# A vision block on one core: a softmax by tile of four images, other orders in the first pair and the last two groups, and a last part reached without a jump

## The chip, the cores and the metric

The kernel runs on one core of one Trainium2 chip. The core has TensorE (PE in the rows, its weight loads PEld), VectorE (DVE), ScalarE (ACT), GpSimd (POOL) and SyncE (SP), which here only starts transfers. The engines share SBUF and PSUM and meet through semaphores: each runs its own list of instructions in order and stops at a wait. The metric is the time of one execution on the device, in microseconds (us).

## The reference, cut to what matters

32 images become 25 patches each and one class token, 26 tokens of 192 numbers. Then come one attention (12 heads of 16), a second attention (12 query heads and 3 key heads of 64, with rotation), and a feed-forward part in which each token goes to 2 of 16 experts. All of it is in 32-bit floats.

```python
h = _L0_tok_ref(x, W, b)                                    # patches, one matmul of 768 x 192
h = concatenate([cls_tok, h], axis=1)
h = h + _L0_attn_ref(_layernorm(h), W_attn, b_attn, W_proj, b_proj)
# _L0_ffn_ref(_layernorm(h)):
h = x + attention(rms_norm(x, norm1_w), w_qkv, w_out)       # scores, causal, softmax(axis=-1), @ v
moe_in = rms_norm(h, norm2_w)
out = h + moe_ffn(moe_in, w_router, w_gate_up, w_down)      # top 2 of 16 experts for each token
```

## The kernel before

The 32 images lie in 8 tiles of 4 images (32 rows each, 26 of them real). Two tiles are a group; there are groups 0 to 3. For a group the first attention is cut into stages `a1` to `a8`, the second attention and the router's logits into `b1` to `b8`. Each engine has a function of the same name for what it does in a stage, and the order of the calls at the end of an engine's block is the order of its instructions. No scheduler is at work: the order is written out by hand.

- Start. SP loads patches 0, then the patch weights (`bcls` to `wpatch`), then patches 1 to 3. ACT loads the constants in two parts. TensorE runs 19 matmuls on zeros (L1605), the matmul of the embedding's bias (L1608), and then `patch`, 6 matmuls for each of tiles 0 to 3 (L1388).
- First pair. Groups 0 and 1 go through `a1` to `a8` side by side by the helper `lead`: both groups' stage, then the next stage. `a2` turns the normalised rows (L1367, copied by ACT L727), `a3` makes keys, values and queries (L1410, L1415, L1423; ACT copies L741, L732, L749; DVE spreads the keys, L1025), `a4` the scores (L1436) and the softmax, `a5` turns the probabilities (L1455, copied by L765 and L767), `a6` multiplies by the values (L1467; DVE L1044), `a7` turns (L1367, copied by L773), `a8` projects (L1482) and DVE adds the residual (L1055).
- Middle. For g = 0 and 1 the second attention of group g lies between stages of the first attention of group g + 2. `b1` turns, `b2` makes values (L1502) and five parts of keys and queries (L1518), which DVE multiplies by the rotation (L1077) and POOL adds (L612); `b3` the scores (L1535) and the softmax: `row_max` (L973), `less_max` (L979), ACT's exponential (L794), sums, reciprocals and the product (L991, L993, L1094), each of the two tiles' worth before ACT goes on; `b4` turns the probabilities (L1552; copies L803, L1107), `b5` multiplies by the values (L1568, L1574; copies L808, L1112), `b6` is the output projection (L1585) with DVE's sum (L1118) and the mean square, `b7` and `b8` the router.
- Last two groups. Groups 2 and 3 do `b1` to `b8` with nothing beside them but the routing of the first half of the tokens: `choose(0)` and `place(0)` on DVE, `ranks(0)` on PE.
- Experts. 16 steps on 112 gathered rows each, then steps for overflow. In this execution 2 overflow steps run (18 steps in all); the code holds 12, nested in `shared_tiles`: each step is inside `If(used > j)`, and what ends the part stands behind it in `If(used == j)`, so the way out of step 17 leads past the code of steps 18 to 27.
- `keep_busy` (L1378) is a run of matmuls whose results nobody reads. One written 32-bit matmul is two rows in the trace.

## Time and profile before

| | |
|---|---|
| median of 3 runs | 267.78 us (267.71 to 268.35) |
| the profiled execution, its own time | 267.6 us |
| its span, first to last instruction | 265.6 us |
| busy: PE, DVE, ACT, POOL | 232.0, 142.3, 91.1, 88.5 us |
| chain that ended last, by engine | PE 58%, DVE 14%, issue 12%, POOL 6%, DMA 5% |
| mean granted TensorE clock | 0.968 |

The span is what the profile covers; the run's own time is 2.0 us more. An engine's busy time is not its share of the end: what counts is the chain of work and waits that leads to the last instruction. In it PE has most, the rest is waits between engines.

### The profile page before, as it was taken

The numbers are of one execution on the slowest core, as the hardware profiler recorded it, in microseconds if no ns is written. First come the engines' busy times: TensorE is split into PE (matmuls) and PEld (weight loads), VectorE is DVE, ScalarE is ACT, GpSimd is POOL, SyncE is SP. The second block draws the span as 40 slices with busy tenths as digits, with TensorE's granted clock in tenths as the row PEclk, the third lists the DMA queues.
The fourth block names the chain that finished last, engine by engine and source line by source line (L and its number), as shares of the span: only waits on it lengthen the run. The fifth ranks groups of instructions, "written<-read, shape, count | busy, mean of one in ns | idle before, by whom it ended". The sixth has DMA issues, their size and how long they took to land.

```text
span 265.6 us, 5730 instructions
## 1 busy us (share of the span) xinstructions
PE 232.0 (87%) x2288; PEld 206.5 (78%) x2288; DVE 142.3 (54%) x377; ACT 91.1 (34%) x248; POOL 88.5 (33%) x95
## 2 busy tenths in 40 slices
PE   8988989799999899899899799997999999999500
PEld 8886888679887788779799789876898898984200
DVE  0057844787835788546874975452766232332105
ACT  0838662435533327441333222104333233322100
POOL 5026001265002492021743105027466455422110
PEclk9999999999999999799999999999999999999955
DMA  7703698005101015001000001437998699910135
GB/s 262 317 2 118 246 424 344 2 0 191 48 2 27 0 15 225 2 0 25 2 0 2 0 2 28 120 97 245 353 381 301 180 321 386 380 36 17 33 112 191
DMA packets 13378, 36.13 MB, mean 136 GB/s; under 512 B 1924, under 2 KB 6100, under 8 KB 13092
## 3 DMA queue, kind: packets, MB, share of 16 engines
q1 hardware_dynamic: 10420, 30.82, 32.2%
q0 software_dynamic: 1776, 3.25, 3.9%
q10 hardware_dynamic: 1152, 1.65, 1.7%
q8 instruction: 20, 0.33, 0.5%
q14 instruction: 10, 0.08, 0.1%
HBM read 32.13 MB, written 3.59 MB: 134 GB/s over the span
## 4 chain that ended last, share of the span: by engine, by line
PE 58%; DVE 14%; issue 12%; POOL 6%; DMA 5%; ACT 4%; POOLq 0%; SPq 0%; ACTq 0%; DVEq 0%
PE banks L1518 7%; PE banks L1585 6%; PE banks L1388 6%; PE banks L1726 5%; POOL parts L669 3%; PE banks L1535 3%; PE banks L1758 3%; PE banks L1605 3%; PE banks L1720 3%; PE banks L1410 2%; PE banks L1467 2%; PE banks L1415 2%; PE banks L1423 2%; PE banks L1367 2%; DMA patches<-parts 2%
## 5 line engine op out<-in xcount | busy, mean ns | idle before, releaser
L669 POOL DMA_INDIRECT parts<-front,entry_rows x18 | 19.0, 1058 | 32.1 <-DVE front L1317 31.8
L1518 PE MATMUL banks<-experts,front 96*96 96x208 f32 x160 | 29.5, 339 | 0.0
L1518 PEld LDWEIGHTS banks<-experts,front 96*96 96x96 f32 x160 | 25.7, 163 | 2.2 <-DVE logits L1131 0.3
L612 POOL TENSOR_TENSOR experts<-experts 96x416 f32<-96x416 f32 x20 | 21.2, 1068 | 17.8 <-DVE experts L1077 17.8
L1726 PE MATMUL banks<-probs_by_key,experts 128*128 128x112 f32 x192 | 25.5, 282 | 0.0
L1726 PEld LDWEIGHTS banks<-probs_by_key,experts 128*128 128x128 f32 x192 | 22.6, 191 | 1.7
L1077 DVE TENSOR_TENSOR experts<-banks,constants 96x416 f32<-96x416 f32 x40 | 21.3, 581 | 4.3 <-PE banks L1518 3.7
L566 POOL TENSOR_TENSOR rstd_a<-variance_a,constants 128x2 f32<-128x2 f32 (+1 forms) x8 | 6.9, 862 | 47.3 <-DVE variance_a L954 32.7
L663 POOL DMA_INDIRECT front<-moe_in,entry_rows x19 | 18.1, 953 | 11.9 <-issue 5.3
L1306 DVE TENSOR_TENSOR probs_by_key<-banks,probs_by_key 128x112 f32<-128x112 f32 x48 | 10.6, 269 | 20.4 <-ACT probs_by_key L898 17.7
L898 ACT ACTIVATE probs_by_key<-banks 128x112 f32<-128x112 f32 x48 | 11.4, 264 | 29.0 <-PE banks L1726 29.0
L1758 PE MATMUL banks<-experts,probs_by_key 128*112 128x192 f32 x96 | 18.4, 327 | 0.0
L1317 DVE TENSOR_SCALAR front<-banks,entry_gates 112x192 f32<-112x192 f32 (+1 forms) x18 | 7.5, 416 | 20.2 <-PE banks L1758 14.5
L1025 DVE TENSOR_TENSOR experts<-experts,constants 96x1248 f32<-96x1248 f32 x8 | 14.4, 1840 | 3.9 <-ACT experts L741 3.9
L1720 PE MATMUL banks<-probs_by_key,experts 64*128 64x112 f32 x192 | 14.8, 286 | 1.6 <-ACT probs_by_key L891 1.0
L1720 PEld LDWEIGHTS banks<-probs_by_key,experts 64*128 64x128 f32 x192 | 12.0, 187 | 5.3 <-issue 4.7
L1378 PE MATMUL banks<-constants 128*128 128x96 f32 x128 | 16.1, 277 | 0.0
L566 POOL TENSOR_TENSOR rstd_b<-variance_b,constants 128x2 f32<-128x2 f32 x4 | 2.8, 709 | 39.1 <-DVE variance_b L1120 39.1
L1378 PEld LDWEIGHTS banks<-constants 128*128 128x128 f32 x128 | 15.1, 192 | 0.4 <-issue 0.4
L1758 PEld LDWEIGHTS banks<-experts,probs_by_key 128*112 128x112 f32 x96 | 14.8, 176 | 0.2 <-issue 0.2
L1585 PE MATMUL banks<-front,attended 128*128 128x192 f32 x72 | 13.5, 346 | 0.2 <-DVE attended L1112 0.2
L1367 PE MATMUL banks<-constants,experts 128*96 128x128 f32 x64 | 10.5, 281 | 3.4 <-DVE experts L1077 1.7
(213 smaller groups left out, 445.7 us busy)
## 6 DMA issues: line engine op xcount, KB each, us to landing
experts<-wgu SPq DMA_DIRECT2D x16, 576.0 KB, 6.1
experts<-wgu SPq DMA_DIRECT2D x6, 768.0 KB, 6.1
experts<-wdn SPq DMA_DIRECT2D x16, 288.0 KB, 5.1
patches<-xp SPq DMA_DIRECT2D x6, 384.0 KB, 5.6
experts<-wdn SPq DMA_DIRECT2D x1, 2304.0 KB, 13.1
front<-fw SPq DMA_DIRECT2D x1, 1840.0 KB, 6.9
front<-fw SPq DMA_DIRECT2D x1, 776.0 KB, 9.0
attended<-xp SPq DMA_DIRECT2D x2, 384.0 KB, 7.7
```

The costliest lines, as they stand in the source:

```text
L612: pool.tensor_tensor(to, w.tmp[:, n % 2, :, 0], w.tmp[:, n % 2, :, 1], ALU.add).then_inc(rope_add, 1)
L663: pool.indirect_dma_start(xy[rows_of(j), j * D:j * D + D], None, moe_in, bass.IndirectOffsetOnAxis(ent_rows[rows_of(j), 0, j:j + 1], 0)).t ...
L669: pool.indirect_dma_start(parts, bass.IndirectOffsetOnAxis(ent_rows[rows_of(j), 1, j:j + 1], 0), xy[rows_of(j), j * D:j * D + D], None).th ...
L1077: last = dve.tensor_tensor(w.tmp[:, n % 2, m], eo, turn[:, m].unsqueeze(2).to_broadcast([C, 2, GI, S]), ALU.mult)
L1367: last = pe.transpose(bank[0:C, 256 * c + 128 * t:256 * c + 128 * t + 128], src[:, t, C * c:C * c + C], eye)
L1378: mm(bank[:, 0:96], eye, eye[:, 0:96], start=True, stop=True)
L1388: last = mm(bank[:, D * t:D * t + D], patches(n)[:, 128 * k:128 * k + 128], wpatch[:, k, :], start=(k == 0), stop=(k == PK - 1))
L1518: last = mm(w.ps[(2, 3, 0)[n % 3]][0:C, CT * e:CT * e + CT], wqk2[:, k, (n + 4) % 5, e, :], real(w.fTb, k), start=(k == 0), stop=(k == 1))
L1585: last = mm(w.ps[(3, 0)[t]][:, 0:D], w.ot2[:, k, t, :], wout[:, k, :], start=(k == 0), stop=(k == 5))
L1720: mm(banks[half][c][:, 0:TILE], big[rows, a + 2 * FF + 128 * c:a + 2 * FF + 128 * c + 128], xT[rows, 128 * half:128 * half + TILE], start= ...
L1726: mm(banks[half][c][:, 0:TILE], big[:, b:b + 128], xT[:, 128 - 128 * half:128 - 128 * half + TILE], start=False, stop=True)\
L1758: last = mm(ps[5][0:TILE, 0:D], hT[j % 2][:, 128 * k:128 * k + TILE], big[:, j * 3 * D + D * k:j * 3 * D + D * k + D], start=(k == 0), sto ...
```

## The change

Five parts, beside a few renamed helpers.

1. Start: patches 0 and the patch weights come in two halves each (`begin_in`), TensorE starts on the first halves, the bias matmul stands behind the first tile's patches and in bank 6, 13 matmuls on zeros are left of 19, and ACT starts the second part of the constants when the first halves are in.
2. First pair: `lead` is written out. PE turns group 1 between the values and the queries of group 0, and from `a5` on the two groups alternate, with group 0 ahead; ACT's copies follow.
3. Second attention's softmax by tile: DVE and ACT go on with a tile as soon as it is there. PE waits for each tile.
4. Last two groups: `b1(3)` and `b3(2)` move into `b2`, and `b4` to `b6` of group 2 stand ahead of group 3's. DVE does the softmax of group 2 between the rotations of group 3. Two `keep_busy` calls go (8 and 4), that in `b1(0)` falls from 9 to 4.
5. Expert part: `If(used == j)` stands ahead of step j instead of behind all later steps, on PE and DVE.

```diff
-NFIRST = _C["mask1"][0]
+NFIRST = _C["head_of_row"][0]
...
-            load_x(0)
-            load_front("bcls", "wpatch", patch_w_in)
+            a, b = _F["bcls"][0], sum(_F["wpatch"])
+            for n in range(2):
+                cols = slice(n * PK * 64, (n + 1) * PK * 64)
+                sp.dma_start(patches(0)[:, cols], xp[0][:, cols]).then_inc(begin_in[n], 16)
+                half = b - PK * D // 2
+                cols = slice(half, b) if n else slice(a, half)
+                sp.dma_start(front[:, cols], fw[:, cols]).then_inc(begin_in[n], 16)
...
             act.dma_start(ct[:, 0:NFIRST], cst[:, 0:NFIRST]).then_inc(first_in, 16)
+            act.wait_ge(begin_in[0], 32)
             act.dma_start(ct[:, NFIRST:], cst[:, NFIRST:]).then_inc(consts_in, 16)
 
             act.wait_ge(first_in, 16)
-            act.wait_ge(consts_in, 16)
...
                 if g == 0:
+                    a2(1)
                     act.wait_ge(pads_a, 4)
                     act.wait_ge(v_done, 1)
                     copy_values(w, (0, 1))
...
+                if g == 0:
+                    copy_values(w, (2, 3))
...
-            lead([nothing, a2, a3, a4, a5, nothing, a7, nothing])
+            a2(0)
+            for phase in (a3, a4, a5, a7):
+                phase(0)
+                phase(1)
...
                 for n in range(5):
                     if n == 1 and g < 2:
                         a1(g + 2)
+                    if n == 1 and g == 3:
+                        less_max_by_tile(2)
+                    if n == 2 and g == 3:
+                        weigh(2)
...
+            def less_max_by_tile(g):
+                w = B[g]
+                for t in range(GT):
+                    heads = slice(12 * t, 12 * t + 12)
+                    dve.wait_ge(s_done[1], g * GT + (t + 1))
+                    bank = logits_of(1, w, 104)[t]
+                    dve.tensor_reduce(mx[w.s][0:104, heads], bank, AX.X, ALU.max).then_inc(max_ready[1], 1)
+                    dve.wait_ge(max_ready[1], g * GT + (t + 1))
+                    dve.tensor_tensor(w.s3[:, heads, :], bank, mx[w.s][0:104, heads].unsqueeze(2).to_broadcast([104, 12, S]),
+                                      ALU.subtract).then_inc(sub_ready[1], 1)
...
                 w = B[g]
-                row_sums(g, 1, w, 104)
-
...
                 for t in range(GT):
-                    last = dve.tensor_tensor(
+                    heads = slice(12 * t, 12 * t + 12)
+                    dve.wait_ge(exp_ready[1], g * GT + (t + 1))
+                    dve.tensor_reduce(sm[w.s][0:104, heads], w.s3[:, heads, :], AX.X, ALU.add).then_inc(sum_ready[1], 1)
+                    dve.wait_ge(sum_ready[1], g * GT + (t + 1))
+                    dve.reciprocal(rc[w.s][0:104, heads], sm[w.s][0:104, heads]).then_inc(rc_ready[1], 1)
+                    dve.wait_ge(rc_ready[1], g * GT + (t + 1))
+                    dve.tensor_tensor(
                         w.p2[:, t, :, :, 0:S],
...
-                last.then_inc(p2_ready, 1)
+                        rc[w.s][0:104, heads].rearrange("p (i g) -> p g i", i=IPT).unsqueeze(3)
+                        .to_broadcast([104, G, IPT, S]), ALU.mult).then_inc(p2_ready, 1)
...
+            def attended_sum(g, t):
+                w = B[g]
+                dve.wait_ge(wo_done, g * GT + (t + 1))
+                dve.tensor_tensor(w.zB[:, t, :], w.ps[(3, 0)[t]][:, 0:D], w.zB[:, t, :], ALU.add).then_inc(x2_ready, 1)
+
+            def mean_square(g):
...
+            def rows_to_route(g):
+                w = B[g]
...
@@ -1201,16 +1243,17 @@
             b2(2)
             choose(0)
             b2(3)
-            softmax(2, 1, B[2], 104)
-            weigh(2)
-            softmax(3, 1, B[3], 104)
             b4(2)
+            b5(2)
+            place(0)
+            less_max_by_tile(3)
+            attended_sum(2, 0)
             weigh(3)
-            b5(2)
+            attended_sum(2, 1)
+            mean_square(2)
             b4(3)
-            place(0)
             b5(3)
-            b6(2)
+            rows_to_route(2)
             b6(3)
             b8(2)
             b8(3)
...
+                if n:
+                    pe.wait_ge(x_in[n % 4], n // 4 * 16 + (16 if n % 4 else 0))
                 for k in range(PK):
+                    if n == 0 and k % (PK // 2) == 0:
+                        pe.wait_ge(begin_in[k // (PK // 2)], 32)
                     last = mm(bank[:, D * t:D * t + D], patches(n)[:, 128 * k:128 * k + 128], wpatch[:, k, :],
                               start=(k == 0), stop=(k == PK - 1))
...
+                        if g == 0 and t == 0:
+                            pe.wait_ge(first_in, 16)
+                            mm(ps[6][:, 0:D], const("who", 2), bcls, start=True, stop=True).then_inc(base_done, 1)
...
+                if g == 0:
+                    a2(1)
...
-                    if g == 3 and n == 4:
-                        ranks(0)
+                    if g == 2 and n == 4:
+                        b1(3)
+                    if g == 3 and n == 1:
+                        b3(2)
...
-                    keep_busy(w.ps[3], (0, 8, 4, 0)[g])
-                pe.wait_ge(p2_ready, g + 1)
-                for n in range(G):
-                    for t in range(GT):
+                    keep_busy(w.ps[3], (0, 8, 0, 0)[g])
+                for t in range(GT):
+                    pe.wait_ge(p2_ready, g * GT + (t + 1))
...
-            for _ in range(19):
+            for _ in range(13):
                 mm(ps[7][:, 0:96], zeros[:, 0:128], zeros[:, 0:96], start=True, stop=True)
-            pe.wait_ge(first_in, 16)
-            pe.wait_ge(patch_w_in, 16)
-            mm(ps[0][:, 0:D], const("who", 2), bcls, start=True, stop=True).then_inc(base_done, 1)
-            pe.wait_ge(base_ready, 1)
...
                 if q == 0:
-                    pe.wait_ge(v2_ready, 3)
+
+                    pe.wait_ge(sub_ready[1], 3 * GT)
                 pe.wait_ge(sum_set, 1)
...
+            a1(0)
+            a1(1)
+            a2(0)
+            a3(0)
+            a3(1)
+            a4(0)
+            a4(1)
+            patch(2, 0)
+            a5(0)
+            patch(2, 1)
+            a6(0)
+            a5(1)
+            a7(0)
+            a6(1)
+            a8(0)
+            a7(1)
+            a8(1)
...
             b2(2)
-            b1(3)
             b2(3)
-            b3(2)
+            ranks(0)
+            b4(2)
+            b5(2)
             b3(3)
-            b4(2)
-            keep_busy(B[2].ps[0], 8)
-            b5(2)
+            b6(2)
             b4(3)
-            b6(2, range(1))
             b5(3)
-            b6(2, range(1, GT))
             b6(3)
...
             def shared_tiles(j):
+                with pe.If(used == j):
+                    if j > E:
+                        h_turn(j - 1)
+                    down(j - 1)
                 if j < STEPS:
                     with pe.If(used > j):
                         step(j)
                         shared_tiles(j + 1)
-                with pe.If(used == j):
-
-                    if j > E:
-                        h_turn(j - 1)
-                    down(j - 1)
```

TensorE's first pair, before: from the patches to the first scores. L1367 is a turn, L1410 keys, L1415 values, L1423 queries, L1436 scores.

```order
L1388 MATMUL banks<-front,patches 128x192 x12
L1388 MATMUL banks<-front,attended 128x192 x12
L1367 MATMUL banks<-constants,experts 96x128 x4
L1410 MATMUL banks<-experts,front 96x208 x4
L1415 MATMUL banks<-front,experts 128x192 x4
L1423 MATMUL banks<-experts,front 96x256 x4
L1367 MATMUL banks<-constants,experts 96x128 x4
L1410 MATMUL banks<-experts,front 96x208 x4
L1415 MATMUL banks<-front,experts 128x192 x4
L1423 MATMUL banks<-experts,front 96x256 x4
```

The same place after (L1434 patches, L1444 the bias, L1410 turns, L1459 keys, L1464 values, L1474 queries):

```order
L1434 MATMUL banks<-front,patches 128x192 x6
L1444 MATMUL banks<-front,constants 128x192
L1434 MATMUL banks<-front,patches 128x192 x6
L1434 MATMUL banks<-front,attended 128x192 x12
L1410 MATMUL banks<-constants,experts 96x128 x4
L1459 MATMUL banks<-experts,front 96x208 x4
L1464 MATMUL banks<-front,experts 128x192 x4
L1410 MATMUL banks<-constants,experts 96x128 x4
L1474 MATMUL banks<-experts,front 96x256 x4
L1459 MATMUL banks<-experts,front 96x208 x4
L1464 MATMUL banks<-front,experts 128x192 x4
```

The bias matmul went behind the first six patch matmuls, and group 1's turns went from behind group 0's queries to ahead of them.

TensorE's last two groups, before, from group 3's turns: L1502 values, L1518 parts of keys and queries, L1535 scores, L1552 turned probabilities, L1568 and L1574 times values, L1585 output projection.

```order
L1518 MATMUL banks<-experts,front 96x208 x4
L1535 MATMUL banks<-experts 104x78 x32
L1378 MATMUL banks<-constants 128x96 x4
L1552 MATMUL banks<-constants,probs 128x104 x6
L1378 MATMUL banks<-constants 128x96 x8
L1568 MATMUL banks<-probs_by_key,experts 64x4x26 x16
L1574 MATMUL banks<-probs_by_key,experts 64x2x26 x16
L1552 MATMUL banks<-constants,experts 128x104 x6
L1585 MATMUL banks<-front,attended 128x192 x6
L1568 MATMUL banks<-front,experts 64x4x26 x16
L1574 MATMUL banks<-front,experts 64x2x26 x16
L1585 MATMUL banks<-front,attended 128x192 x6
```

The same stretch after, from group 3's turns to group 2's projection (L1569 parts, L1583 scores, L1661 and L1663 ranks, L1600 turned probabilities, L1616 and L1622 times values, L1633 projection):

```order
L1583 MATMUL banks<-experts 104x78 x16
L1569 MATMUL banks<-experts,front 96x208 x16
L1661 MATMUL banks<-one_hot_sum,constants 128x80
L1663 MATMUL banks<-one_hot_sum,constants 128x64
L1663 MATMUL banks<-one_hot_sum,constants 128x48
L1663 MATMUL banks<-one_hot_sum,constants 128x32
L1663 MATMUL banks<-one_hot_sum,constants 128x16
L1600 MATMUL banks<-constants,probs 128x104 x6
L1616 MATMUL banks<-probs_by_key,experts 64x4x26 x16
L1622 MATMUL banks<-probs_by_key,experts 64x2x26 x16
L1583 MATMUL banks<-experts 104x78 x16
L1633 MATMUL banks<-front,attended 128x192 x12
```

Group 2's scores moved ahead of four of group 3's five parts; the ranks stand behind the parts; group 2 is through its projection before group 3's probabilities are turned; the fillers are gone.

DVE in that stretch, after (L1095 rotation, L1105 maximum, L1107 less maximum, L1123 sums, L1125 reciprocals, L1127 product, L1139 copy of `b4`). Before, all ten rotations stand ahead of the softmax.

```order
L1107 TENSOR_TENSOR experts<-banks,rowmax_b 104x312
L1095 TENSOR_TENSOR experts<-banks,constants 96x416 x2
L1123 TENSOR_REDUCE rowsum_b<-experts 104x12
L1125 RECIPROCAL rowrecip_b<-rowsum_b 104x12
L1127 TENSOR_TENSOR probs<-experts,rowrecip_b 104x12x26
L1123 TENSOR_REDUCE rowsum_b<-experts 104x12
L1125 RECIPROCAL rowrecip_b<-rowsum_b 104x12
L1127 TENSOR_TENSOR probs<-experts,rowrecip_b 104x12x26
L1095 TENSOR_TENSOR experts<-banks,constants 96x416 x6
L1139 COPY probs_by_key<-banks 128x208
```

Six rotation instructions, three parts of group 3, now stand behind group 2's softmax.

## Rows read from the trace of the kernel before

**Rows 1.** The page: slices of the span, PE's busy tenths, and the clock.
```profile
PE   8988989799999899899899799997999999999500
PEclk9999999999999999799999999999999999999955
```
**Rows 2.** Timeline of PE: start, length, line, what, [idle before].
```profile
5.63 2.48 PE L1605 MATMUL banks<-zeros 128*128 128x96 f32 x17
```
**Rows 3.** The chain of waits, in order of time: start, length, what.
```profile
1.04 7.07 PE banks L1605 x38
9.16 8.07 PE banks L1388 x48
38.20 2.59 PE banks L1467 x82
156.97 6.06 PE banks L1585 x36
```
**Rows 4.** Transfers of the start: KB each, us from issue to landing.
```profile
front<-fw SPq DMA_DIRECT2D x1, 672.0 KB, 6.4
constants<-cst ACTq DMA_DIRECT2D x1, 226.0 KB, 4.3
```
**Rows 5.** Busy time by stretch: PE, PEld, DVE, ACT, POOL, clock, DMA share, GB/s.
```profile
1.00:4.50 3.50, 3.46 (x16) 3.46 (x17) 0.00 (x0) 0.00 (x0) 3.00 (x5) 1.00 0.71 242
105.00:109.00 4.00, 2.44 (x78) 2.10 (x76) 2.82 (x7) 2.77 (x9) 0.00 (x0) 0.99 0.00 0
109.00:112.00 3.00, 3.00 (x20) 2.90 (x12) 1.82 (x3) 1.57 (x3) 0.00 (x0) 0.50 0.02 5
150.00:154.00 4.00, 2.60 (x78) 2.21 (x78) 3.31 (x6) 1.46 (x3) 0.87 (x1) 1.00 0.00 0
```
**Rows 6.** Timelines of PE, ACT and DVE in the first pair.
```profile
24.85 1.65 PE L1410 MATMUL banks<-experts,front 96*96 96x208 f32 x8 [1.33 <-ACT experts L727]
24.82 2.03 ACT L732 ACTIVATE probs_by_key<-banks 32x96 f32<-32x96 f32 x8
27.34 2.82 DVE L1025 TENSOR_TENSOR experts<-experts,constants 96x1248 f32<-96x1248 f32 x2 [2.61 <-ACT experts L741]
43.96 0.56 DVE L1055 TENSOR_TENSOR experts<-banks,experts 128x384 f32<-128x384 f32 x1 [2.59 <-PE banks L1482]
```
**Rows 7.** Timeline of PE, the middle.
```profile
106.79 0.75 PE L1552 MATMUL banks<-constants,probs 104*128 104x104 f32 x6 [1.00 <-DVE probs L1094]
```
**Rows 8.** Timelines of PE and DVE, the last two groups.
```profile
131.44 1.54 PE L1502 MATMUL banks<-front,experts 96*128 96x192 f32 x8 [1.01 <-ACT experts L780]
140.94 6.01 PE L1535 MATMUL banks<-experts 122*104 122x78 f32 x64
138.64 1.08 DVE L1077 TENSOR_TENSOR experts<-banks,constants 96x416 f32<-96x416 f32 x2 [0.32 <-PE banks L1518]
133.74 0.26 DVE L1165 TENSOR_REDUCE first_half_sum<-one_hot_sum 128x16 f32<-128x64 f32 x1
144.44 0.86 DVE L979 TENSOR_TENSOR experts<-banks,rowmax_b 104x312 f32<-104x312 f32 x2
146.10 0.80 DVE L991 TENSOR_REDUCE rowsum_b<-experts 104x24 f32<-104x624 f32 x1 [0.79 <-ACT experts L794]
147.27 0.88 DVE L1094 TENSOR_TENSOR probs<-experts,rowrecip_b 104x312 f32<-104x312 f32 x2
151.67 1.30 DVE L1094 TENSOR_TENSOR experts<-experts,rowrecip_a 104x312 f32<-104x312 f32 x2
155.24 1.16 DVE L1187 TENSOR_TENSOR front<-constants,slot 128x448 f32<-128x448 f32 x2
```
**Rows 9.** One line each, ns min/median/max: PE's branches of the expert part.
```profile
L1807 PEldq COMPARE_BRANCH  x3: 65/93/3617, 238.3 to 246.4; - x3
L1810 PEldq COMPARE_BRANCH  x3: 77/218/241, 250.1 to 251.8; - x3
```
**Rows 10.** Timeline of PE, the end of the expert part.
```profile
250.24 0.54 PE L1749 MATMUL banks<-constants,probs_by_key 128*128 128x128 f32 x3 [2.71 <-issue]
```

61 lines of the change are left out of this document (29 added, 32 removed).

## The prediction

> **What bounds the kernel now.** I read the page's slices first [rows 1]: TensorE is nine or ten tenths busy nearly everywhere, so a gain must either take a wait of TensorE away or make work before it start earlier. Then the chain of waits in order of time, which shows where that busy row is filler or waiting: 7.07 us of matmuls on zeros at the start [rows 3], 1.33 us for a copy of ScalarE in the first pair [rows 6], about 1 us each in the middle [rows 7] and before group 3's values [rows 8], and 2.71 us of "issue" near the end [rows 10]. The windows last, for the clock [rows 5]. Times below are on the clock of the kernel before; each part's gain is then carried through, since later parts follow from earlier ones.
>
> **Start.** TensorE's 38 rows on zeros take 7.07 us, the last 17 of them 2.48 [rows 2, 3]; so the first 21 took 4.6, or 0.22 each, at the lower clock level. 13 matmuls are 26 rows: 5.7 us, to 6.7. Are the first halves there? They are 576 KB, with 239 KB of first constants beside them: 815 KB, or 834 thousand bytes. By 4.5 the chip has moved 3.5 x 242 = 847 thousand [rows 5], and the 226 KB of constants landed at 5.0 (issued at 0.74, 4.3 to landing [rows 4]); so they come between 5 and 6, before the zeros end. The patches then start at 6.7 instead of 9.16. The bias matmul, 0.3 us, now stands between the tiles; its addition on VectorE runs beside the second tile. Gain 9.16 - 6.7 - 0.3 = 2.2 us; the 48 rows of patches, 8.07 us or 0.168 each, are unchanged [rows 3], and the bias matmul is two such rows. ScalarE's mask copies no longer wait for the second constants and start some 2 us earlier; the new wait holds nothing else. That transfer comes later, but its first reader is the spreading of keys, far behind. Bounds: if the halves landed only when the whole matrix does now, 1.18 + 6.4 = 7.6 [rows 4], the gain is 1.2; if the zeros ran at their mean pace (26 x 0.186 = 4.8, to 5.9) it is 3.0.
>
> **First pair.** Group 1's turned rows no longer wait behind group 0's queries: TensorE turns them at 21.4, ScalarE copies them by 22.6 beside the queries, and group 1's keys follow at 23.5 instead of 24.85, so the wait of 1.33 goes [rows 6]. What is late next is ScalarE. It stands idle until the copy at 22.0, then does the same work in another order: value copies 2.0, queries 0.8, value copies 2.03 [rows 6], so the keys of group 1 are copied from 27.4 instead of 26.9 (24.82 + 2.03 [rows 6]), 0.5 late. VectorE's spreading (2.82 [rows 6]) starts at 27.9 and ends at 30.7, so group 1's scores end at 32.0 instead of 31.85: the 1.3 us are lost again there. The gain comes behind it. Before, both groups' products with the values are done (2.59 for the two [rows 3]) before either is projected. Now group 0 goes ahead: its product from 37.05 (the copies of its probabilities end at 37.0, 0.3 late) to 38.35, group 1's turns to 39.15, group 0's turn to 39.7, group 1's product from 40.05 (copies) to 41.35, group 0's projection to 42.7. VectorE adds the residual at 42.9 instead of 43.96 [rows 6]: 1.05 us. This leads on to `b1(0)`, and the fewer fillers there (4 instead of 9) end before it. Gain 1.0; bounds 0 (if ScalarE's lateness is passed on) and 1.3 + 0.5 = 1.8.
>
> **Middle, twice.** By tile, the first tile's maximum and subtraction move into VectorE's wait for the second tile. Against that stand a second sum and reciprocal: half a sum is about 0.45 (a whole one 0.80, a maximum over 12 heads like it), and the chain of sum, reciprocal, product about 1.2 for a tile, 2.4 for two, against 2.05 now (146.10 to 147.27 + 0.88 [rows 8]). For group 0 TensorE has patches to do meanwhile: nothing. For group 1 it waits 1.00 [rows 7]; the first tile's turns go into that wait, but VectorE's copy behind it is not earlier, so the next matmuls start when they do now. I take 0, with 0.5 either way for both together.
>
> **Last two groups.** First TensorE: the turn of group 3 before group 2's last part hides ScalarE's copy, and the wait of 1.01 goes [rows 8]. Group 3's values end at 131.8, its first part at 133.3, group 2's scores (half of 6.01 [rows 8]) at 136.2, the other four parts at 141.9, the ranks at 142.7, group 2's turned probabilities at 143.3. Now VectorE, which has become the bound: group 2's last rotation ends at 131.5, `choose(0)` takes 3.0 (from the rotation's end at 131.1 to 133.74 + 0.26 [rows 8]) to 134.5, one rotation 1.05 (1.08 alone [rows 8]), the softmax of group 2 to the subtraction 1.9 (two maxima of 0.5, like half sums, and 0.86 [rows 8]) to 137.4, a rotation at 137.65 to 138.7, ScalarE's exponentials ready at 138.9 and 139.3 (they stand behind `keys(3)`), the weighing 2.4 to 141.2, three rotations of 1.05 and a copy to 144.9. TensorE idles from 143.3 to 144.9, multiplies by the values to 146.0, does group 3's scores to 148.9 and group 2's projection (4.05: 24 of 36 rows of 6.06 [rows 3]) to 153.0. VectorE: copy 0.8, `place(0)` 2.3 (154.1 to 155.24 + 1.16 [rows 8]), the softmax of group 3 to 150.8, one sum at 151.1, weighing to 154.1 (its product takes 1.30 for two here [rows 8]). Then the square and two copies, group 3's product from 155.65 to 156.65, a copy of 0.8, and group 3's projection from 157.5 to 161.5. Before it ended at 163.0 [rows 3]. Gain 1.5, with the clock untouched.
>
> The clock is not untouched, I think. Between 153.0 and 157.5 TensorE would have 1.6 us of work in 4.5. Before, in 105 to 109 it had 2.44 in 4.0 and the clock fell from 2.4 to 1.2 GHz; in 150 to 154 it had 2.60 in 4.0, where two `keep_busy` calls and a part of a projection lie, and it did not fall [rows 5]. Those fillers go. What a fall costs stands behind the first: from 109 to 112 TensorE was busy 3.00 us at 0.50 [rows 5], work that is half as long at the upper level, so 1.5. I charge that: the projection of group 3 would be what runs at the lower level. Net 0; bounds from +1.5 gained to 2.0 lost (a second fall in the idle stretch at 143 to 145, and VectorE slower than I have it).
>
> **The end.** After step 17's matmuls, TensorE's branch at 246.4 takes 3617 ns [rows 9]; it leads past the code of ten steps. Its work starts at 250.24, after 2.71 us idle, while everything it needs is there at 247.5 [rows 10]. The end of the whole part hangs on that (matmul, scaling, scatter, reading back, sum). With `If(used == j)` ahead it comes without a jump, and the far jump falls behind the work. Instead two short branches are taken, past the same bodies that now cost 218 and 241 ns [rows 9]; both fall where TensorE's queue still holds matmuls. Gain 2.7; bounds 2.2 (both short ones seen) and 2.8. The row speaks of distance: 3617 ns far, 218 and 241 near. The Trainium skill (Runtime: NRT & Kernel Launch, section "Instruction fetch mechanics") says that a taken branch whose target lies outside the pages already fetched must wait for a transfer of the target's page; by that rule a short branch which crosses such an edge would cost as much as the far one, and the change adds two taken branches. The rows show none of that for these bodies; if both crossed, it would be the slower rival below.
>
> **Sum.** 2.2 + 1.0 + 0 + (1.5 - 1.5) + 2.7 = 5.9 us. The profiled execution took 267.6 us (span 265.6), the median is 267.78, 0.2 above it: 267.8 - 5.9 = 261.9 us. The span after would be 259.7.
>
> **Rivals.**
> - The clock does not fall in the last part, since the gaps are shorter than my sum: 260.4. For it: VectorE and TensorE are within 0.4 us of each other at 151, so small errors close the gaps. Against: 1.6 us of work in 4.5.
> - VectorE is the bound to the end of the last two groups, or the clock falls twice: the part loses 1.5 to 2.0, 263.6. For it: its list is full from 131.5 to 144.9.
> - The halves do not come early (each half in its own transfer, with more and shorter rows): gain 1.2 at the start, 262.9.
> - Slower: the skipping branches cost what the far one does. Two of 3.6, less some 0.1 hidden in the queue each, are 7.0 against 2.7 removed: 4.3 lost, and with 3.2 gained before, 1.1 slower, 268.9. It decides from 3 us for each branch. Against it: 218 and 241 ns for the same bodies.
> - The change does not do what it says (a wait stays through another semaphore): 267 to 268.
>
> **How the numbers follow.** No difference that a measurement can tell is 0.3%, 0.8 us. Chances: the forecast 0.42, no fall of the clock 0.20, VectorE or a second fall 0.18, late halves 0.12, slower by the branches 0.03, little or nothing 0.05. Faster by over 0.3% is then 0.95 (with part of the last), the same 0.02, slower 0.03. The range goes from 258.9 (no fall, the start at its upper bound of 3.0 and 0.7 from the pair) to 264.8 (the rival at 263.6, with late halves on top).
>
> **What would show it.** In the profile after: the first patch matmul at 6.7 and no wait at the second half; no wait of TensorE for group 1's keys, but about 1 us before its scores; the residual's addition 3.2 us earlier than 43.96; the first matmul of group 3's projection preceded by about 1 us idle, and a granted clock of 0.50 behind it; no wait of 2.7 before the last step's turns, and all of VectorE's rows of half a sum near 0.45. It is wrong if a wait for a transfer stands before the patches, if the clock falls in the routing or the experts, or if the branch rows of the skipped bodies are longer than 1 us.

## The result and the profile after

| | time, us (runs) | ratio to before, 95% interval | profiled execution |
|---|---|---|---|
| before | 267.86 (267.71 to 268.35, 4 runs) | | 267.6, span 265.6, mean clock 0.968 |
| changed | 265.88 (265.57 to 266.13, 4 runs) | 0.9922 [0.9904, 0.9941] | 266.13, span 264.1, mean clock 0.954 |

The change makes the kernel 2.0 us faster. I had forecast 5.9 us and 261.9; the time lies above the whole range. The ratios, here and below, leave out runs more than 1.5% above the fastest of their kernel and are not the quotients of the medians (in experiment 4 they are 0.9927 and 0.9900), so where a reading turns on it I give both, or all runs.

The slices of the page, TensorE's row and the clock's, stand against [rows 1]: where the clock had one dip ahead of the last slices it has three.

```profile
PE   8989798899899898999997969988999999999900
PEclk9999999999999999799999597999999999999975
```

The timeline of TensorE at the start (start, length, engine, line, operation, count, idle before):

```profile
1.04 5.86 PE L1653 MATMUL banks<-zeros 128*128 128x96 f32 x26 [1.04 <-POOL one_hot_sum L561]
6.69 2.73 PE L1434 MATMUL banks<-front,patches 128*128 128x192 f32 x12
9.36 0.59 PE L1444 MATMUL banks<-front,constants 2*128 2x192 f32 x2
9.88 2.22 PE L1434 MATMUL banks<-front,patches 128*128 128x192 f32 x12
15.83 0.60 PE L1410 MATMUL banks<-constants,experts 128*96 128x128 f32 x4
```

The same stage in the kernel before:

```profile
17.06 0.60 PE L1367 MATMUL banks<-constants,experts 128*96 128x128 f32 x4
```

The patches start at 6.69 instead of 9.16 [rows 3], as forecast. But the clock's first rise, at 6.50 in the profile of before, is at 7.89 here, and the first 12 rows take 2.73 us where the next 12 take 2.22. (The clock figures of the page and of the windows count the time ahead of the first rise as full speed. The rise shows in the rows themselves: in the profile of before the rows on zeros start every 0.21 us up to it and every 0.11 us behind it.) The bias matmul moves the next patches by 0.52 (from 9.36 to 9.88), not 0.3. The stage behind the patches starts at 15.83. It was at 17.06 before: 1.23 us gained, where I had 2.2.

The first pair, rows of TensorE and VectorE that answer to [rows 6]:

```profile
29.52 1.30 PE L1487 MATMUL banks<-experts 128*32 128x156 f32 x32 [1.47 <-DVE experts L1039]
26.55 2.82 DVE L1039 TENSOR_TENSOR experts<-experts,constants 96x1248 f32<-96x1248 f32 x2 [3.06 <-ACT experts L745]
41.69 0.56 DVE L1069 TENSOR_TENSOR experts<-banks,experts 128x384 f32<-128x384 f32 x1 [1.01 <-PE banks L1531]
118.48 0.56 DVE L1069 TENSOR_TENSOR experts<-banks,experts 128x384 f32<-128x384 f32 x1 [1.98 <-PE banks L1531]
```

The wait of 1.33 before the keys is gone and one of 1.47 before group 1's scores has come, as the prediction had it, and the residual is added at 41.69 instead of 43.96: 2.27 in all, 1.04 of it the pair's own. The last row is the same addition for group 3. Before, it stood here:

```profile
120.80 0.56 DVE L1055 TENSOR_TENSOR experts<-banks,experts 128x384 f32<-128x384 f32 x1 [1.98 <-PE banks L1482]
```

So 2.32 are gained by then, and the middle gave about nothing.

Then the last two groups, TensorE's timeline, which answers to [rows 8], and the windows over it (busy time of PE, PEld, DVE, ACT, POOL, then the clock, the DMA share, GB/s):

```profile
140.24 0.73 PE L1600 MATMUL banks<-constants,probs 104*128 104x104 f32 x6
142.68 0.62 PE L1616 MATMUL banks<-probs_by_key,experts 32*64 32x104 f32 x32 [1.71 <-DVE probs_by_key L1139]
143.61 5.14 PE L1583 MATMUL banks<-experts 122*104 122x78 f32 x32
148.54 5.44 PE L1633 MATMUL banks<-front,attended 128*128 128x192 f32 x24
158.14 5.79 PE L1633 MATMUL banks<-front,patches 128*128 128x192 f32 x24 [0.99 <-DVE patches L1144]
163.76 0.60 PE L1410 MATMUL banks<-constants,experts 128*96 128x128 f32 x4
```

```profile
140.00:144.40 4.40, 2.69 (x82) 2.46 (x82) 2.96 (x6) 1.42 (x3) 3.76 (x4) 1.00 0.01 4
144.40:151.20 6.80, 6.80 (x35) 6.80 (x35) 4.03 (x12) 0.94 (x3) 0.62 (x1) 0.50 0.00 0
154.00:158.00 4.00, 1.75 (x70) 1.26 (x68) 2.24 (x7) 1.55 (x4) 1.67 (x2) 1.00 0.02 6
158.00:161.50 3.50, 3.36 (x11) 3.39 (x12) 0.65 (x2) 0.00 (x0) 0.00 (x0) 0.51 0.18 46
```

The clock falls twice: 144.42 to 151.25, behind the idle 1.71 us before the products with group 2's values, and 158.07 to 161.49, behind the gaps of group 3. The projections, 24 rows each, take 5.44 and 5.79 us. In the first stretch TensorE is busy without a gap and still stays at the lower of its two levels (1.2 GHz) for all of it. Group 3's projection ends at 163.9 instead of 163.0, although the part was entered 2.3 us earlier: it loses 3.2.

The end, two lines of branches and TensorE's rows that answer to [rows 9, 10]:

```profile
L1864 PEldq COMPARE_BRANCH  x3: 71/233/370, 239.4 to 247.5; - x3
L1869 PEldq COMPARE_BRANCH  x3: 77/77/3732, 239.8 to 249.8; - x3
```

```profile
247.41 1.18 PE L1821 MATMUL banks<-experts,probs_by_key 128*32 128x192 f32 x24
248.52 0.55 PE L1807 MATMUL banks<-constants,probs_by_key 128*128 128x128 f32 x3
```

The far jump is still there, 3732 ns, but it no longer stands ahead of the last step's turns and matmuls; the two short ones cost 233 and 370 ns under matmuls that are still queued, and the last turns follow without a wait. The rows ahead of this place stand 1.06 later than before (247.41 instead of 246.35), the last scatter stands 1.85 earlier (251.59 instead of 253.44): this part gained 2.9.

So, by the two profiles: -1.2 (start) -1.0 (pair) -0.1 (middle) +3.2 (last two groups) -2.9 (end) = -2.0. The last scatter stands 1.85 earlier, the spans differ by 1.5 and the medians by 2.0. What follows the last scatter takes 12.2 us in the one profile and 12.5 in the other (11.4 to 13.8 over all the profiles below), so a sum of parts can't be held to the measured time closer than that.

### The profile page after: what moved, and what is told of

Its sections match the earlier page's. It is cut to its first block, busy times and chain, and to the rows that moved or that the text cites. A ratio compares the mean times of both kernels' runs of the same rounds, so it can differ in the third digit from the quotient of the medians.

```text
span 264.1 us, 5648 instructions
## 1 busy us (share of the span) xinstructions
PE 232.5 (88%) x2242; PEld 207.1 (78%) x2242; DVE 142.3 (54%) x385; ACT 91.8 (35%) x252; POOL 88.2 (33%) x95
## 3 DMA queue, kind: packets, MB, share of 16 engines
q10 hardware_dynamic: 1152, 1.65, 1.8%
## 4 chain that ended last, share of the span: by engine, by line
PE 55%; DVE 17%; issue 11%; POOL 7%; ACT 5%; DMA 4%; POOLq 0%; ACTq 0%; DVEq 0%
PE banks L1633 7%; PE banks L1434 6%; PE banks L1784 5%; PE banks L1569 4%; PE banks L1583 4%; POOL parts L675 3%; DVE experts L1095 3%; PE banks L1816 3%; PE banks L1778 3%; PE banks L1410 2%; PE banks L1653 2%; PE banks L1531 2%; PE banks L1421 2%; DMA patches<-parts 2%; PE banks L1459 2%
## 5 line engine op out<-in xcount | busy, mean ns | idle before, releaser
L1569 PE MATMUL banks<-experts,front 96*96 96x208 f32 x160 | 29.6, 339 | 0.0
L1569 PEld LDWEIGHTS banks<-experts,front 96*96 96x96 f32 x160 | 25.6, 163 | 2.2 <-DVE logits L1173 0.3
L1095 DVE TENSOR_TENSOR experts<-banks,constants 96x416 f32<-96x416 f32 x40 | 21.2, 580 | 2.4 <-PE banks L1569 1.6
L912 ACT ACTIVATE probs_by_key<-banks 128x112 f32<-128x112 f32 x48 | 11.4, 263 | 29.1 <-PE banks L1784 29.1
L1633 PE MATMUL banks<-front,attended 128*128 128x192 f32 x72 | 14.9, 372 | 0.2 <-DVE attended L1144 0.2
L1633 PEld LDWEIGHTS banks<-front,attended 128*128 128x128 f32 x72 | 14.3, 226 | 0.5 <-ACT attended L818 0.4
L1583 PEld LDWEIGHTS banks<-experts 96*104 96x104 f32 (+1 forms) x128 | 14.2, 193 | 0.3
L1583 PE MATMUL banks<-experts 96*104 96x78 f32 (+1 forms) x128 | 14.4, 279 | 0.0
```

What stands on the lines that cost most here:

```text
L1095: last = dve.tensor_tensor(w.tmp[:, n % 2, m], eo, turn[:, m].unsqueeze(2).to_broadcast([C, 2, GI, S]), ALU.mult)
L1569: last = mm(w.ps[(2, 3, 0)[n % 3]][0:C, CT * e:CT * e + CT], wqk2[:, k, (n + 4) % 5, e, :], real(w.fTb, k), start=(k == 0), stop=(k == 1))
L1583: last = mm(w.ps[t][0:104, G * S * i:G * S * (i + 1)], w.qr_all[0:(C + S, C)[e], e, IPT * t + i].rearrange("p r q -> p (r q)"), w.kbd2_all ...
L1633: last = mm(w.ps[(3, 0)[t]][:, 0:D], w.ot2[:, k, t, :], wout[:, k, :], start=(k == 0), stop=(k == 5))
```

## Experiments

I call a stretch in which the granted clock stands at the lower level a fall. Theory A: the last two groups lose by TensorE's clock alone. The order of the change opens gaps there, and the filler that stood between the groups' turning and their products is gone; with the clock up the order is worth what I summed. The rival: the order itself is slower, VectorE being the bound, and filler would not help. (The texts on record beneath name further theories where they state them.) The experiments ran on three chips, with runs of before on the same chip beside them: 268.19 us with 1 to 4, 267.95 with 5 to 8, 268.23 with 9 to 11.

**1. Filler in the three gaps of the changed kernel.**

```diff
             b4(2)
+            keep_busy(B[2].ps[0], 8)
             b5(2)
...
             b4(3)
+            keep_busy(ps[6], 4)
             b5(3)
+            keep_busy(ps[6], 4)
             b6(3)
```

> The changed kernel with fillers whose results nobody reads: 8 matmuls between b4(2) and b5(2), 4 between b4(3) and b5(3), 4 ahead of b6(3). Nothing else differs. Theory A (the expected gain of the last two groups was lost to TensorE's clock, which stood at 0.50 from 144.4 to 151.2 and from 158.1 to 161.5): the clock stays at 1.00 through the last two groups, scores of group 3 take 2.9 us instead of 5.1, both projections 4.1 instead of 5.4 and 5.8, and the time falls by 3.5 to 5 us, to 261 to 262.4. Theory B (the new order itself is slow, VectorE being its bound): the clock may stay up, but the fillers only add to waits, and the time stays within 1 us of 265.9.

Measured: 259.86 us (258.96 to 262.09, 6 runs), ratio 0.9697 [0.9659, 0.9734]. The windows and TensorE's rows of this kernel in the same part:

```profile
140.00:144.40 4.40, 4.40 (x101) 4.25 (x100) 3.07 (x10) 0.69 (x1) 2.55 (x4) 1.00 0.01 4
144.40:151.20 6.80, 6.23 (x55) 5.92 (x62) 5.51 (x15) 2.24 (x7) 0.50 (x1) 1.00 0.00 0
```

```profile
138.40 0.73 PE L1600 MATMUL banks<-constants,probs 104*128 104x104 f32 x6
138.97 1.94 PE L1421 MATMUL banks<-constants 128*128 128x96 f32 x16
141.78 3.16 PE L1583 MATMUL banks<-experts 122*104 122x78 f32 x32
144.78 4.11 PE L1633 MATMUL banks<-front,attended 128*128 128x192 f32 x24
153.04 4.14 PE L1633 MATMUL banks<-front,patches 128*128 128x192 f32 x24
157.01 0.60 PE L1410 MATMUL banks<-constants,experts 128*96 128x128 f32 x4
```

The useful work is the same. From the turning (L1600) to the end of group 3's projection (L1410) it is 18.61 us here and 23.52 in the changed kernel: 4.91 less. By its rows that is 5.14 - 3.16 = 1.98, 5.44 - 4.11 = 1.33 and 5.79 - 4.14 = 1.65, together 4.96. This settles it for theory A, and it is the lowest median of the study, though kernels 5, 7 and 8 are not told apart from it by time. It came out 1 to 2.5 us below what I expected. Two more sources show in its profile: the clock did not fall in the middle either (below), and it first rose at 5.59 instead of 7.89, which put the stage behind the patches at 15.24 instead of 15.83.

**2. The changed kernel with the old order and the old filler in the last two groups.** On all engines the calls of groups 2 and 3 stand as before; only the softmax stays per tile.

```diff
-                    keep_busy(w.ps[3], (0, 8, 0, 0)[g])
+                    keep_busy(w.ps[3], (0, 8, 4, 0)[g])
...
             b2(2)
+            b1(3)
             b2(3)
-            ranks(0)
+            b3(2)
+            b3(3)
             b4(2)
+            keep_busy(B[2].ps[0], 8)
             b5(2)
-            b3(3)
-            b6(2)
             b4(3)
+            b6(2, range(1))
             b5(3)
+            b6(2, range(1, GT))
             b6(3)
...
```

> The changed kernel with the orders and fillers of the last two groups as they were before (on all engines); the start, the first pair, the softmax by tile and the end stay. Theory A and B alike: without the clock's falls in this part the time is 3.2 us below the changed kernel's, 262.7, the end of group 3's projection standing 2.3 us earlier than before. If the three other parts had not brought 5 us together, it would be above 264.

Measured: 261.29 us (260.58 to 262.34, 6 runs), ratio 0.9752 [0.9725, 0.9778]. So the new order without filler costs 4.4 to 4.6 us against the old (265.71 to 265.88 beside 261.29), and with filler it gains 1.4 by the medians. The profiles measure the part by itself, from VectorE's addition of group 3's residual to TensorE's turns behind group 3's projection:

| kernel | TensorE's clock at the lower level in it, us | the part, us |
|---|---|---|
| before, and the kernels of 3, 4, 10 and 11, which leave this part as before | 0 | 42.05 to 42.07 |
| old order, softmax by tile (2) | 0 | 41.24 |
| new order, all gaps filled (1, 7, 8) | 0 | 40.37 to 40.38 |
| new order, first gap filled (5) | 3.41 | 41.95 |
| new order, later gaps filled (6) | 10.24 | 45.02 |
| the changed kernel | 6.83 + 3.41 | 45.28 |
| the changed kernel once more (9) | 6.83 + 6.83 | 46.63 |

With the clock up the new order is worth 0.87 us, the softmax by tile another 0.81, and the whole part 1.7, where I had summed 1.5. On top of the part's 40.4 us, each us at the lower level costs 0.45 to 0.48. Kernel 2 itself came out 1.4 us below my 262.7. In its profile the turns behind group 3's projection stand 4.05 us earlier than before (158.80 instead of 162.85), where I had expected 2.3: I had left out the 0.8 of the softmax by tile, and the patches were through 0.7 sooner than in the changed kernel's profile (15.10 instead of 15.83).

**3. The end alone**, on the kernel before.

```diff
             def shared_tiles(j):
+                with pe.If(used == j):
+                    if j > E:
+                        h_turn(j - 1)
+                    down(j - 1)
                 if j < STEPS:
                     with pe.If(used > j):
                         step(j)
                         shared_tiles(j + 1)
-                with pe.If(used == j):
-                    if j > E:
-                        h_turn(j - 1)
-                    down(j - 1)
...
```

VectorE's block has the same move.

> The kernel before with the last part reached without a jump (If(used == j) ahead of step j on TensorE and VectorE), nothing else. Forecast and first reading of the trace after agree: 2.7 to 2.9 us less than before, 265.0 to 265.2. The rival that two short branches cost as much as the far one gives 272.

Measured: 265.18 us (264.25 to 267.45, 6 runs), ratio 0.9902 [0.9866, 0.9937]: 3.0 us gained by the medians, 2.6 by the ratio (1.7 to 3.6). Its rows at the end:

```profile
246.32 1.18 PE L1763 MATMUL banks<-experts,probs_by_key 128*32 128x192 f32 x24
247.43 0.55 PE L1749 MATMUL banks<-constants,probs_by_key 128*128 128x128 f32 x3
```

No wait stands between them where there were 2.71 us [rows 10]. The first of these rows stood at 246.35 before, and the last scatter is at 250.50 instead of 253.44: 2.9 us by the trace.

**4. The start alone**, on the kernel before: halves of patches 0 and of the weights, each with its semaphore, 13 matmuls on zeros, the bias matmul between the tiles.

```diff
+                    if n == 0 and k % (PK // 2) == 0:
+                        pe.wait_ge(begin_in[k // (PK // 2)], 32)
...
-            for _ in range(19):
+            for _ in range(13):
                 mm(ps[7][:, 0:96], zeros[:, 0:128], zeros[:, 0:96], start=True, stop=True)
```

> The kernel before with the start alone: halves, 13 matmuls on zeros, bias matmul behind the first tile. Theory C (the first patches run at the lower clock level now, and the bias matmul costs 0.5): 1.2 us less than before, 266.6; where the clock rises earlier in an execution, up to 2.2 less. The forecast's size, 2.2, would give 265.7 in every run.

Measured: 265.50 us (264.58 to 267.76, 12 runs), ratio 0.9927 [0.9893, 0.996]: 2.0 us by the ratio, 1.1 to 2.9 in the interval, and 2.7 by the medians. Seven of the runs lie at 264.6 to 265.6 and five at 267.4 to 267.8; what parts them is open. TensorE's rows in the profiled one:

```profile
6.09 1.17 PE L1397 MATMUL banks<-front,patches 128*128 128x192 f32 x6
8.00 1.24 PE L1397 MATMUL banks<-front,patches 128*128 128x192 f32 x6 [0.74 <-DMA front<-fw]
9.18 0.59 PE L1407 MATMUL banks<-front,constants 2*128 2x192 f32 x2
15.65 0.60 PE L1373 MATMUL banks<-constants,experts 128*96 128x128 f32 x4
```

Here the clock rose at 5.42, so the zeros ended sooner and the first six patch rows ran at the upper level; but then TensorE waited 0.74 for the second half of the weights, which came at 8.0. The gain by this trace is 17.06 - 15.65 = 1.4. One pair of traces says little here, since the first rise comes at another place in each execution (4.92 to 7.89). The same stage starts at 16.51 to 17.68 in the four profiles with the old start (before, 3, 10, 11) and at 15.04 to 15.83 in the nine with the new one; the means, 17.16 and 15.50, are 1.7 apart. In five of the nine TensorE waited 0.16 to 0.74 for the second half, and in the three where the clock rose last, at 7.50 and 7.89, the first patches ran at the lower level. My 2.2 left both out, and the timed runs do not tell 1.4 from 2.2.

**5 and 6. Filler in the first gap only, and in the two later gaps only.** The edit is that of kernel 1 with its first line alone, and with its other two lines alone.

> The changed kernel with filler only in the first of the three gaps: eight matmuls between the probability transposes and the products with the values of group 2; nothing in the two gaps of group 3. Theory A (the loss in the last two groups is TensorE's clock, in two separate falls, 144.42 to 151.25 and 158.07 to 161.49): the first fall goes, and with it 2.2 us (rows of L1583, 5.14 against 3.16) and 1.3 us (L1633, 5.44 against 4.11) less what VectorE sets there; the second fall stays and keeps its 1.7 us (L1633, 5.79 against 4.14): about 262.0 to 263.0. Theory B (filler anywhere pays because it keeps the clock up at the other places too): the fall at 158 goes as well, or moves, and the time is that of all three fillers, 259.9. Theory C (the gaps are independent of the clock): 265.9.

Measured, first gap only: 260.85 us (259.46 to 263.04, 6 runs), ratio 0.9719 [0.9677, 0.9762].

> The changed kernel with filler only in the two gaps of group 3 (four matmuls each), none in group 2's. Theory A: the two stretches at half clock from 144.4 to 151.2 stay and with them about 3.3 us; the one from 158.1 goes and gives back about 1.7 us: 263.8 to 264.6. Theory B (the first fall is followed by the second because the first delays work; filler in the later gaps can't help once the first is there): about 265.9. Sum rule: what this and the kernel with only the first filler gain should together be what all three gained (6.0 us).

Measured, later gaps only: 263.15 us (259.28 to 266.39, 6 runs). The windows of both, the first kernel's first:

```profile
142.00:154.60 12.60, 10.49 (x197) 9.82 (x196) 9.11 (x25) 3.61 (x9) 4.07 (x6) 1.00 0.01 3
154.60:158.10 3.50, 3.22 (x10) 3.25 (x11) 0.79 (x3) 0.02 (x1) 0.00 (x0) 0.51 0.19 46
```

```profile
140.00:143.10 3.10, 1.39 (x70) 1.22 (x69) 1.88 (x5) 0.74 (x2) 2.75 (x3) 1.00 0.00 0
143.10:153.40 10.30, 10.30 (x62) 10.20 (x52) 5.12 (x14) 1.62 (x3) 1.24 (x2) 0.50 0.01 2
153.40:160.00 6.60, 6.26 (x102) 5.83 (x102) 4.39 (x13) 2.01 (x6) 1.67 (x2) 1.00 0.01 4
```

Each gap has its own fall: with the first filled, only the later stretch is left (154.66 to 158.07); with the later ones filled, only the first, and it lasted 10.24 us in this execution (to 153.35). In these executions theory B, that filler anywhere helps everywhere, does not hold. By the medians both kernels came out below theory A's ranges (260.85 where it had 262.0 to 263.0, 263.15 where it had 263.8 to 264.6), and the first lies nearer theory B's 259.9: the profiled executions were the slowest of their kernels, and the clocks of the others are as high or higher (table below). The sum rule holds only roughly in the medians (5.0 and 2.7 gained against 265.88, together 7.7, where all three gained 6.0), and the medians hide that the falls are a matter of the execution. The six runs of each kernel, mean granted clock and time, say it better; kernel 9 is the changed kernel unedited:

| kernel | clock: time, us, each run |
|---|---|
| changed, unedited (9) | 0.950: 266.74, 0.950: 266.91, 0.956: 265.65, 0.957: 265.77, 0.960: 264.48, 0.974: 261.69 |
| later gaps filled (6) | 0.951: 266.39, 0.956: 266.06, 0.959: 263.96, 0.969: 262.34, 0.976: 260.72, 0.978: 259.28 |
| first gap filled (5) | 0.966: 262.47, 0.966: 263.04, 0.973: 261.28, 0.979: 260.41, 0.980: 259.46, 0.981: 259.58 |
| all filled (1) | 0.974: 262.09, 0.975: 260.31, 0.979: 261.06, 0.980: 259.41, 0.981: 258.96, 0.982: 259.15 |

All four kernels lie along one line: a straight line through the 24 runs gives 265.9 at 0.954 and 259.7 at 0.980, and the runs lie 0.5 us about it, at most 1.1. One us at the lower level takes 0.5 of 264 us, or 0.0019, off the mean clock, and by the line that is 0.45 us of time: what the table of experiment 2 has by the part alone. (The mean clock also holds the last 9 to 12 us of each execution, where TensorE has little or nothing left to do and the clock is down again; they are alike enough not to break the line.) A filler changes how often the clock falls, and these runs show nothing else that it does to the time.

**7. The middle's softmax whole again**, in the kernel of experiment 1 (groups 0 and 1 only).

```diff
-                for t in range(GT):
+                if g < 2:
+                    act.wait_ge(sub_ready[1], (g + 1) * GT)
+                    act.activation(w.sc[0:104, :], w.sc[0:104, :], ACT.Exp, scale=HD2 ** -0.5)\
+                        .then_inc(exp_ready[1], GT)
+                for t in range(GT if g >= 2 else 0):
...
```

VectorE's sum, reciprocal and product for groups 0 and 1 are whole again too.

> The changed kernel with all three fillers, but with the second attention's softmax of groups 0 and 1 as it was before the change (one exponential, one row sum, one reciprocal for the group, products behind them); groups 2 and 3 stay per tile. My step for the middle was 0 (within 0.5): then 259.9, like the kernel with three fillers. Rival (the split gains about 0.3 to 0.7 us a group, since TensorE begins the first tile's transposes earlier: 102.82 there): 260.4 to 261.3. Rival (the split costs VectorE about 1.2 us of small instructions a group, hidden in one profile by the clock): 258.7 to 259.4.

Measured: 260.95 us (259.48 to 261.46, 6 runs), ratio 0.9716 [0.968, 0.9752], against 0.9697 [0.9659, 0.9734] by tile: not told apart by time. The traces do better, since the stretch from group 2's residual to group 3's can be cut out of every profile. VectorE's additions in the kernel of experiment 1:

```profile
81.53 0.56 DVE L1069 TENSOR_TENSOR experts<-banks,hidden 128x384 f32<-128x384 f32 x1 [1.98 <-PE banks L1531]
116.64 0.56 DVE L1069 TENSOR_TENSOR experts<-banks,experts 128x384 f32<-128x384 f32 x1 [1.98 <-PE banks L1531]
```

| stretch, us | no fall in it | one fall in it |
|---|---|---|
| softmax by tile | 35.11 (1), 35.10 (9) | 36.38 (changed), 36.17 (2), 36.37 (5), 36.15 (6) |
| softmax whole | 35.25 (3), 35.26 (10) | 36.46 (before), 36.51 (4), 36.61 (7) |

The numbers in brackets are those of the experiments. The split is worth 0.15 us where nothing falls (and nothing in the half of the middle ahead of this stretch, 40.4 us with either). The fall is 3.41 us long and lies between 105.4 and 112.3 where there is one; it costs 1.0 to 1.4, less than the 1.5 I charged for one, and less than the 1.58 of the one fall of kernel 5 in the last groups. That part of what runs in it waits for other engines anyway would explain this; it is not shown.

**8. Eight more filler matmuls in the middle gaps of group 1**, in the kernel of experiment 1.

```diff
                 for t in range(GT):
+                    if g == 1 and t == 1:
+                        keep_busy(w.ps[0], 4)
                     pe.wait_ge(p2_ready, g * GT + (t + 1))
...
             def b5(g):
                 w = B[g]
+                if g == 1:
+                    keep_busy(w.ps[0], 4)
```

> The changed kernel with the three fillers and eight more matmuls in the gaps of group 1's turning (four between the two tiles' transposes, four ahead of the products with the values), where a fall was seen at 105 to 109 in most profiles. If in some executions of the kernel with three fillers the clock still falls there, its median comes down by part of 1.5 us: 258.8 to 259.6, and the spread of its runs (258.96 to 262.09) becomes narrower. If no execution falls there, or the filler lies in the way of the work: 259.9 to 260.5.

Measured: 260.75 us (259.13 to 261.49, 5 runs), ratio 0.9726 [0.9691, 0.9762]. No gain that can be told, and if anything the other way. In its profile the clock stays up, but the stretch of the table above takes 35.27, 0.16 more than without the filler.

**9. The changed kernel, unedited, once more**, beside the next two.

> The changed kernel itself, unedited, beside the same runs of before as the next two. Theory A (its loss in the last two groups is falls of the clock, and which of them fall differs from execution to execution): its times lie on one line with those of the kernels with filler against the mean granted clock, about 1.75 us for each stretch of 3.4 us at the lower level: 266 at 0.954, and 259 to 260 in an execution at 0.98, if there is one; the median between 262 and 266. Theory C (a fixed cost of the new order, which filler happens to take away): 265.5 to 266.2 in every run, whatever the clock.

Measured: 265.71 us (261.69 to 266.91, 6 runs), the runs of the table of experiment 6. The windows of the profiled execution:

```profile
142.20:149.00 6.80, 6.80 (x37) 6.80 (x37) 4.64 (x12) 1.25 (x3) 1.21 (x2) 0.50 0.01 2
149.00:155.80 6.80, 5.13 (x91) 4.62 (x89) 3.49 (x11) 1.84 (x7) 1.61 (x2) 1.00 0.01 1
155.80:162.60 6.80, 6.08 (x19) 6.11 (x20) 1.59 (x4) 0.92 (x3) 0.06 (x1) 0.50 0.11 26
```

The same two falls as in the first profile, the second one longer, and none in the middle. One run of the six had a clock of 0.974, and it took 261.69: that is my forecast's time, in the changed kernel as it stands. A cost of the order whatever the clock has no place for that run.

**10. The first pair alone**, on the kernel before, with the 4 fillers instead of 9 in `b1(0)`.

```diff
                 last.then_inc(v_done, 1)
+                if g == 0:
+                    a2(1)
...
-                    keep_busy(w.ps[0], 9)
+                    keep_busy(w.ps[0], 4)
```

> The kernel before with only the first pair's part of the change: the second group's turning issued inside the first group's projections on TensorE and ScalarE, the tokens' patches between the steps, four filler matmuls in place of nine, the transposed copy of the values moved. My step was 1.0 us gained (0 to 1.8), and the two traces gave 1.04: 266.8 to 267.2 beside 267.95. Rival (the gain came from the earlier start, which lets the second group's turning begin in time): 267.7 to 268.2.

Measured: 266.07 us (265.70 to 267.44, 9 runs), ratio 0.9933 [0.9906, 0.996]: 1.8 us, 1.1 to 2.5 by the interval, more than I had expected. Its rows:

```profile
31.07 1.30 PE L1442 MATMUL banks<-experts 128*32 128x156 f32 x32 [1.49 <-DVE experts L1029]
43.24 0.56 DVE L1059 TENSOR_TENSOR experts<-banks,experts 128x384 f32<-128x384 f32 x1 [1.01 <-PE banks L1486]
118.89 0.56 DVE L1059 TENSOR_TENSOR experts<-banks,experts 128x384 f32<-128x384 f32 x1 [1.98 <-PE banks L1486]
```

The residual stands 43.96 - 43.24 = 0.72 earlier. This execution was 0.31 late behind the patches (17.37 instead of 17.06, with the start untouched), so the pair's own gain is 1.03, as in the changed kernel. By group 3's residual it is 120.80 - 118.89 = 1.91, because the clock did not fall in the middle of this execution, with the filler there untouched. Whether that holds in most executions of this kernel or in this one alone, the nine runs don't say: their clocks, 0.968 to 0.972, are those of before.

**11. More filler in the middle, on the kernel before**: 12 matmuls in place of 8 ahead of group 1's turns, 4 more ahead of its products with the values.

```diff
-                    keep_busy(w.ps[3], (0, 8, 4, 0)[g])
+                    keep_busy(w.ps[3], (0, 12, 4, 0)[g])
...
+                if g == 1:
+                    keep_busy(w.ps[0], 4)
```

> The kernel before with eight more filler matmuls in group 1's turning of the probabilities (twelve in place of eight ahead of the transposes, four more ahead of the products with the values), where its clock fell from 108.90 to 112.32. If the fall goes, about 1.5 us: 266.2 to 266.7 beside 267.95, and a clock of 0.98 in place of 0.971. If the fall stays or comes at another place: 267.6 to 268.3.

Measured: 267.88 us (266.75 to 268.46, 12 runs), ratio 0.9985 [0.9963, 1.0008]: at most a small gain. In its profile the fall is gone, but these rows stand later than they did:

```profile
107.76 0.76 PE L1552 MATMUL banks<-constants,probs 104*128 104x104 f32 x6
109.33 0.61 PE L1570 MATMUL banks<-probs_by_key,experts 32*64 32x104 f32 x32
```

They started at 106.79 [rows 7] and 108.10 before. 0.96 of that was there by the first residual (at 44.92, not 43.96), so the filler holds the products up by 0.3, and the stretch between the additions takes 35.53 against 36.46. That is 0.9 gained in this stretch and 0.4 (-0.2 to 1.0) in the runs; the expected 1.5 did not come.

The end of this profile shows one reason. Here is TensorE's last work:

```profile
250.34 0.90 PE L1751 MATMUL banks<-constants,probs_by_key 128*128 128x128 f32 x3 [2.79 <-issue]
251.81 2.15 PE L1765 MATMUL banks<-experts,probs_by_key 128*32 128x192 f32 x24 [0.58 <-ACT probs_by_key L906]
```

The clock fell at 250.16, in the wait behind the far jump, and these rows take 0.90 and 2.15 us where the kernel before had 0.54 [rows 10] and 1.33: 1.2 us. Ahead of them the two executions stood level (246.37 and 246.35); the last scatter is 1.29 later (254.73). In the profile of experiment 10 it was nearly the same, a fall at 249.50, behind that wait, and 2.07 us for the 24 rows. Without the jump's wait (kernel 3, the changed kernel) both rows take 0.55 and 1.18 us in the profiles. So the clock fell ahead of the last step's 24 rows in two of the four profiles that still have the jump's wait, and in none of the nine without it. How often that happens in the kernel before, and how much of the missing gain it is, the runs do not say.

## Why the prediction was wrong

- **Start, 2.2 forecast, 1.2 in the profile of the changed kernel, 1.7 between the means of all profiles.** The first patch matmul at 6.7 was right. The step that failed is "the 48 rows of patches, 8.07 us, are unchanged" with 0.3 for the bias matmul: starting 2.5 us earlier put the first 12 rows under the lower clock level (2.73 for 2.22), and where the clock rose early (kernel 4) TensorE waited 0.74 for the second half, where I had forecast no wait. The sum took both of two things that exclude each other: zeros at the pace of the lower level to 6.7, and patches at the pace of the upper one from there. The bias matmul cost 0.5. Alone on the kernel before, this part gave 2.0 by the ratio and 1.4 by trace.
- **First pair, 1.0 forecast, 1.04 and 1.03 in two traces.** The wait changed its place exactly as worked out: 1.3 us before the keys became 1.5 before the scores, and the gain came behind it.
- **Middle, 0 forecast.** 0.15 gained by the stretches of eleven profiles; between the two compared first, 0.05.
- **Last two groups, net 0 forecast, 3.2 lost.** This is the step that decided. Its timeline for VectorE and TensorE was good: an idle stretch of 1.6 us before the products of group 2's values was forecast and 1.71 came, and with the clock kept up (kernel 1) the part took 1.7 us less than before, where I had 1.5. What failed is the term for the clock. I charged one fall at 1.5 and put it behind group 3's gaps. There were two; the first, behind the idle 1.71, I had seen as a bound ("a second fall in the idle stretch at 143 to 145") and left out of the sum, and it lasted 6.8 us, not the 3 of the stretch I priced from [rows 5]. By rows they cost 3.3 and 1.7, 5.0 together, and 4.9 by the table of experiment 2. The price of one fall of that length was right (1.58 in kernel 5); the number and the length were not: 10.2 us at the lower level, where my 1.5 stands for 3, and the bound of 2.0 lost had the same error in it.
- **The end, 2.7 forecast, 2.9 in two traces.** Right. The short branches took 233 and 370 ns, the far one 3732. The prediction says that the change adds two taken branches; in the whole part there are three taken before and three after, and what the change does is put two short ones ahead of the last work and the far one behind it. The Trainium skill (Runtime: NRT & Kernel Launch, section "Instruction fetch mechanics") says that a taken branch to a page of instructions not yet fetched waits for its transfer. The two short ones show no such wait, and for the far one no run here tells such a transfer from another cost of distance.
- **The rivals.** "VectorE is the bound to the end, or the clock falls twice" was the one that came true, with 263.6 for its price; its first half was wrong (with the clock up the part gained 1.7), its second right, with 3.0 to 3.5 for the clock (the 1.5 of the order and 1.5 to 2.0 lost) where it took 5.0. "The halves do not come early" came true in part. Together they are the 4 us that I missed: 1.0 at the start, 3.2 in the last groups, less 0.3 that the end and the rest gave more.
- **The range** took its upper end, 264.8, from 263.6 and late halves. With 5.0 for the clock in place of 1.5 and all else as it was, the sum is 2.4 us and the time 265.4, within 0.5 of the measured one.
